# Two more weight blocks of the second layer in split halves, and zeros multiplied ahead of the first block

## The diff under test

Value block 0 and query block 2 of L2 are taken in split form. The high half of value block 0 is made by ScalarE at the last step of the first grouped attention, its low half by VectorE after the rows of the second key block. Both halves of query block 2 are made at step 0 of L2, ahead of those of query block 4. The high buffers are dealt out anew. Query block 2, now the first split query block of L2, waits for the halves of x. Eight products of zeros are issued ahead of the first weight block, into a bank that is free.

```
-FIRST_ZEROS, MORE_ZEROS = 8, 2
+FIRST_ZEROS, MORE_ZEROS, ZEROS_AHEAD = 8, 2, 8
-PLAIN_QUERIES = 4
+PLAIN_QUERIES = {"L1": (0, 1, 2, 3), "L2": (0, 1, 3), "L3": (0, 1, 2, 3)}
...
-    return block[1] == "base" and block[0] != "F3" or block[0] in ("L0", "L1") or block[:2] == ("L2", "v")
+    return block[1] == "base" and block[0] != "F3" or block[0] in ("L0", "L1") or block == ("L2", "v", 1)
...
-            ("L1", 8): named("L2", "k0"), ("L1", 9): named("L2", "k1"),
+            ("L1", 8): named("L2", "k0"), ("L1", 9): named("L2", "k1"), ("L1", 11): named("L2", "v0"),
...
-SPLIT_AT["L2", 0], SPLIT_AT["L2", 1], SPLIT_AT["L2", 2] = named("L2", "q4"), named("L2", "o0"), named("L2", "q5", "o1")
+SPLIT_AT["L2", 0], SPLIT_AT["L2", 1], SPLIT_AT["L2", 2] = named("L2", "q2", "q4"), named("L2", "o0"), named("L2", "q5", "o1")
...
-        late_ = block_ in (("L2", "k", 0), ("L2", "k", 1)) or block_[0] == "L1"
+        late_ = block_ in (("L2", "k", 0), ("L2", "k", 1), ("L2", "v", 0)) or block_[0] == "L1"
...
                         for n in split_in(lay, i):
-                            low_w(n)
+                            if STREAM[n] != ("L2", "v", 0):
+                                low_w(n)
...
             take_rows(("L2", "k", 1))
+            low_w(at("L2", "v", 0))
             attend("L2")
...
-                stream_raw(sum_bank[:, :], at("L2", "v", j), lambda c: cT32[:, c, :], True, True).then_inc(values_full, 1)
+                if native(("L2", "v", j)):
+                    stream_raw(sum_bank[:, :], at("L2", "v", j), lambda c: cT32[:, c, :], True, True).then_inc(values_full, 1)
+                else:
+                    stream(sum_bank[:, :], at("L2", "v", j), ctx_rows, True, True).then_inc(values_full, 1)
...
+            for _ in range(ZEROS_AHEAD):
+                nc.tensor.matmul(k_bank, xT[0][:, 0, :], xT[0].rearrange("p c r -> p (c r)"), start=True, stop=True)
             stream_raw(q_bank, at("L0", "q"), lambda c: xT32[:, c, :], True, False, ready=plain_of(0))
...
-                        if i < PLAIN_QUERIES:
+                        if i in PLAIN_QUERIES[lay]:
                             dense_x((lay, "q", i), phase, inside)
                         else:
-                            dense((lay, "q", i), x_rows, phase if i == PLAIN_QUERIES and not wide else None, inside)
+                            dense((lay, "q", i), x_rows, phase if i == (2 if lay == "L2" else 4) and not wide else None, inside)
```

More of the change, by code:

```diff
@@ L99, in native @@
     if block[1] == "q":
-        return block[0] == "L0" or block[2] < PLAIN_QUERIES
+        return block[0] == "L0" or block[2] in PLAIN_QUERIES[block[0]]
     if block[1] == "o":
         return block[2] not in SPLIT_OUTPUTS[block[0]]
-    return block[1] == "base" and block[0] != "F3" or block[0] in ("L0", "L1") or block[:2] == ("L2", "v")
+    return block[1] == "base" and block[0] != "F3" or block[0] in ("L0", "L1") or block == ("L2", "v", 1)
 SPLITTED = [b_ for b_ in STREAM if not native(b_)]
```

## The computation

```
q = rmsnorm_heads(layernorm(x) @ Wq.T)      # 512 -> 32 heads x 128, 8 blocks of 512 columns
k = rmsnorm_heads(ctx @ Wk.T)               # 512 -> 8 heads x 128, 2 blocks
v = ctx @ Wv.T                              # 2 blocks
x = x + softmax(q k.T / sqrt(128)) v @ Wo.T # 4096 -> 512, 8 blocks
```

## The kernel as it stood

| | before |
|---|---|
| time, median of 3 | 305.89 us (305.74 to 330.19) |
| time of the profiled execution | 306.05 us |
| span of its slowest core | 304.3 us |
| granted TensorE clock, cores | 0.999 to 1.000 |
| TensorE matmul busy | 293.0 us (96%) |
| VectorE busy | 208.4 us (69%) |
| ScalarE busy | 138.3 us (45%) |
| chain that ended last: PE, DVE, issue | 67%, 16%, 8% |

### Profiler output for the unedited kernel

The page is one execution under the profiler, slowest core; times in us unless marked ns, Lnnn a source line. Parts: engine busy times, 40 slices in busy tenths (PEclk is TensorE's granted clock), DMA queues, the critical chain, the costliest instruction groups (busy, mean ns, idle before and its releaser), DMA issues.

```text
span 304.3 us, 3972 instructions; the slowest of 8 cores (303.1 to 304.3 us)
## 1 busy us (share of the span) xinstructions
PE 293.0 (96%) x1391; PEld 182.6 (60%) x1391; DVE 208.4 (69%) x339; ACT 138.3 (45%) x262; POOL 12.1 (4%) x17
## 2 busy tenths in 40 slices
PE   8799999999999999999989999999999899999996
PEld 6344544566655445654557666666564678677885
DVE  4227324899986754457888886966249998775884
ACT  3521231364323442465746667522356635547540
POOL 1000100001111001000000000000000000000022
PEclk9999999999999999999999999999999999999999
DMA  6999999999999999999975896106999957000001
GB/s 180 278 334 302 359 322 330 333 309 354 332 324 341 328 275 284 293 283 279 255 249 187 272 255 202 60 0 184 323 266 306 295 176 251 6 0 1 2 0 34
DMA packets 11823, 69.73 MB, mean 229 GB/s; under 512 B 1446, under 2 KB 2470, under 8 KB 3996
## 3 DMA queue, kind: packets, MB, share of 16 engines
q1 hardware_dynamic: 11648, 69.34, 72.4%
q10 hardware_dynamic: 156, 0.14, 0.2%
HBM read 69.22 MB, written 0.26 MB: 228 GB/s over the span
## 4 chain that ended last, share of the span: by engine, by line
PE 67%; DVE 16%; issue 8%; ACT 4%; DMA 4%; SPq 1%; DVEq 0%; ACTq 0%
PE bank L1224 30%; PE bank L1149 6%; PE bank L1155 6%; PE bank L1162 5%; DVE w_low L758 5%; PE o_banks L1470 4%; PE bank L1307 4%; DMA w_ring<-in_w 4%; PE bank L1178 2%; PE bank L1455 2%; DVE small L1024 2%; PE bank L1480 2%; PE bank L1445 1%; ACT w_high L450 1%; DVE small L1036 1%
## 5 line engine op out<-in xcount | busy, mean ns | idle before, releaser
L758 DVE TENSOR_TENSOR w_low<-w_ring,w_high 128x2048 fp32r<-128x2048 f32 x28 | 63.9, 2288 | 8.8 <-ACT w_high L450 8.5
L450 ACT ACTIVATE w_high<-w_ring 128x1024 fp32r<-128x1024 f32 x56 | 55.6, 1048 | 0.0
L1224 PE MATMUL bank<-w_ring,oT 128*128 128x512 f32 x112 | 52.1, 599 | 1.7 <-DMA w_ring<-in_w 1.6
L1224 PE MATMUL bank<-w_ring,l_rows 128*128 128x512 f32 x112 | 51.7, 599 | 0.7 <-ACT l_rows L500 0.7
L1224 PEld LDWEIGHTS bank<-w_ring,l_rows 128*128 128x128 f32 x112 | 20.0, 190 | 21.1 <-issue 20.8
L1224 PEld LDWEIGHTS bank<-w_ring,oT 128*128 128x128 f32 x112 | 19.8, 190 | 21.0 <-issue 19.8
L504 ACT ACTIVATE qT<-bank 128x512 f32<-128x512 f32 x25 | 14.8, 593 | 33.5 <-PE bank L1307 33.4
L550 ACT ACTIVATE s_sb<-s_sb 128x256 f32<-128x256 f32 (+1 forms) x24 | 11.7, 489 | 32.4 <-DVE s_sb L1025 32.3
L1307 PEld LDWEIGHTS bank<-identity,rows 128*128 128x128 f32 x128 | 15.6, 140 | 11.6 <-issue 6.9
L1224 PE MATMUL bank<-w_ring,cT 128*128 128x512 f32 x48 | 22.4, 593 | 0.0
L1470 PE MATMUL o_banks<-pT,v 64*128 64x256 f32 (+1 forms) x96 | 19.6, 413 | 0.7 <-ACT pT L561 0.5
(11 more groups left out here) (184 smaller groups left out, 412.7 us busy)
## 6 DMA issues: line engine op xcount, KB each, us to landing
w_ring<-in_w SPq DMA_DIRECT2D x61, 1024.0 KB, 9.6
w_ring<-in_w SPq DMA_DIRECT2D x2, 512.0 KB, 6.9
packed<-in_packed SPq DMA_DIRECT2D x1, 512.0 KB, 26.3
bias_F<-in_biasF SPq DMA_DIRECT2D x2, 256.0 KB, 16.0
up_F<-in_upF SPq DMA_DIRECT2D x2, 256.0 KB, 7.9
gate_w<-in_gF SPq DMA_DIRECT2D x1, 504.0 KB, 20.1
up_F<-in_upF SPq DMA_DIRECT2D x1, 448.0 KB, 24.0
x<-in_x SPq DMA_DIRECT2D x1, 256.0 KB, 2.9
```

The source lines that it names most:

```text
L450: nc.scalar.activation(high_area(n)[:, half], ring[n % RING][:, half], ACT.Copy).then_inc(w_hi, 1)
L758: nc.vector.tensor_tensor(low_area(n), ring[n % RING][:, :], high_area(n).bitcast(F32), ALU.subtract).then_inc(w_lo, 1)
L1224: ins = nc.tensor.matmul(dst, lhs(c), w[:, c, :], start=first and c == 0, stop=last and c == KC - 1)
```

## A guess before measuring

The prediction took TensorE as busy without a gap at the opening of L2, so cheaper blocks pay only if VectorE delivers in time. Its terms: 305.9 + 0.4 + 0.1 = 306.4 us; it gave 306.3 us, range 304.6 to 307.5.

## Timing with the edit

Run time went up by 0.93%.

The changed kernel is slower: its time is 1.0093 of the time before (95% interval 1.0049 to 1.0136). From 305.9 us that is 308.7 us. The median of its own four executions is 310.12 us, which is 1.4% above the 305.74 and 305.89 us of the kernel before beside it; in the later sessions, on two chips, the kernel before had medians of 307.3 and 306.1 us, so its own time moves by half a per cent between sessions.

What follows compares the result with a forecast made beforehand.

Steps and rivals of the forecast that it cites:

- what the change takes off TensorE: Opening of L2: each block costs 2.73 us in halves, not 3.43 us; two blocks remove 1.4 us from TensorE.
- the wait for the low half of x: Query block 2 of L2: TensorE arrives at about 139 us and waits for VectorE's operation, which ends at 140.8 us.
- the 1.4 us: Opening of L2: TensorE time removed by splitting two blocks, 2 x 0.70 us, said to be spent on a new wait.
- For value block 0 both fit into idle time, and 0.7 us is won.: Opening of L2: its high half on ScalarE and low half on VectorE fill idle time; TensorE gains 0.7 us.
- of which half is taken back later, net +0.4 us: L2 behind query block 2: +0.8 us carried from VectorE's lateness, half recovered later, leaving +0.4 us.
- the zeros ahead of the first block: Kernel start: eight products cost 1.7 to 3.3 us, mostly absorbed by a 1.60 us transfer wait; 0 to +0.3 us.
- The sum: Whole kernel: 305.9 us before, +0.4 us for L2, +0.1 us for the zeros, giving 306.4 us.

## Review

### Why the prediction was wrong

The prediction was 306.3 us with 307.5 us as the upper end. The ratio puts the changed kernel at 308.7 us.

**The main cause.** Query block 2 in split form puts a second low half (2.29 us on VectorE) and a second high half (1.99 us on ScalarE) at the head of the second attention layer, and the low half of value block 0 has by then put VectorE's queue back by 0.79 us already. The gaps that VectorE had there before, 1.73 us, don't take both. With both blocks split the kernel took 1.0093 (95% interval 1.0049 to 1.0136) of the time before. With query block 2 native again and all else of the change kept it took 1.0002 (0.9969 to 1.0036), with value block 0 native again 1.0032 (1.0009 to 1.0054). The loss has two parts. VectorE and ScalarE fall behind, which lengthens the stretch from TensorE's last turn (transposition) of x ahead of this layer to the layer's fifth product of probabilities and values from 58.25 to 59.43 us. And TensorE, waiting 2.27 us for the low half of x, lost its clock on seven of the eight cores of the profiled execution: 0.50 for up to 7 us, 1.3 to 3.0 us more in that stretch. Over four executions 21 of 32 cores had a lowered mean clock. With eight products without use in the wait no core of 40 lost its clock, and the stretch was 59.4 us everywhere.

**Right: what the change takes off TensorE.** Three groups of 0.91 us in place of 3.43 us, 0.7 us for each block. With value block 0 alone split, the stretch became shorter by 0.70 us.

**Right in kind: the wait for the low half of x.** The prediction said that the split query block would wait for it, because the low half of query block 2 goes ahead of that of query block 4. It forecast some 1.8 us (from 139 to 140.8 us) and 2.27 us came: the low half of x was to start near 140.1 us and started, on the same scale, at 140.8 us, since the low half of value block 0 had put the queue back. So the step that follows failed: the block was to end near 141.7 us, about where the native one ended, with the 1.4 us just spent. On the core that kept its clock it ended 1.2 us later than the native one. The Trainium skill's page "TensorE: Matmul & The Clock Gate", section "Architectural detail: the array is 16× 32×32, not 1× 128×128", calls the queues of ScalarE and VectorE strict FIFO. The trace agrees: the operation had its input at 127.84 us and ran at 141.49 us.

**Wrong: "For value block 0 both fit into idle time, and 0.7 us is won."** This is true alone and false in company. Its low half began at 129.58 us and held the norm of query block 0 until 131.79 us, behind which ScalarE starts the next high halves. All that follows began 0.79 us later than before. With query block 2 native the later gaps took this up. With query block 2 split there were none left: query block 2 alone costs 0.40 us, both cost 1.2 us. I had costed each block against the same gaps.

**Wrong: "of which half is taken back later, net +0.4 us".** The prediction carried 2.3 us of lateness less 1.5 us of gaps, 0.8 us. For query block 2 alone that was on the high side: the gaps are 1.73 us, and with value block 0 native the stretch was longer by 0.40 us. With value block 0 ahead of it, it was too low: 0.79 us late at the start, 2.20 us of a further low half, less 1.73 us of gaps, is 1.26 us. And nothing is taken back. The norm of query block 3 comes 1.22 us late and the fifth product of probabilities and values 1.2 us late. In the rest of L2 there was little to take it from: between 165 and 187 us TensorE was busy for 21.6 of 22 us in the kernel before, and VectorE for 17.9 us.

**Missing, and the largest term: the clock.** The wait was priced at its own length. On the slowest core of the profile it cost another 3.0 us: behind the wait the last four products of query block 2 took 2.08 and not 1.20 us, the turn of its rows 1.06 and not 0.60 us, and value block 1 5.34 and not 3.60 us. The Trainium skill's page "TensorE: Matmul & The Clock Gate", section "What's actually happening", gives this gate two states, 1.2 and 2.4 GHz, and says of the point of the change that it varies from run to run. The trace agrees: windows show 1.00 or 0.50, or a mean of the two where it changed within them, and one core kept 1.00 through the same wait of 2.29 us.

**Right on most cores: the zeros ahead of the first block.** They were to be absorbed by the wait for the transfers, at 0 to 0.3 us. They take about 2 us, fill that wait, and without them the kernel was no faster (1.0108 against 1.0093). But on one of the 48 traced cores of the kernels with them they took 3.78 us, and the first block started at 13.89 us where its neighbours started between 9.6 and 10.5 us. The time is that of the slowest core, so one such core sets it.

**The sum.** Its terms add up to 306.4 us, and 306.3 us was given; that decides nothing. The stretch should have carried 1.2 us and not 0.4 us, and on top of that the fall of the clock.

**What moving the wait showed.** With the low half of x made first, or with the halves of query block 4 made a step later, no wait for the low half of x was left, and the stretch was still 59.3 to 59.5 us. Such moves only changed which wait ends last and how often the clock falls: 10 of 32 and 3 of 48 cores. So the one wait in the trace isn't the cause of the 1.2 us; VectorE, in the order of its program, had by then no idle time left but 0.60 us inside each norm (and one of 0.21 us). Another order that fills those wasn't tried.

**Open.** With the zeros ahead and query block 2 native no core of 64 showed a low clock, and with value block 0 native none of 72, where the kernel before had 27 of 208. The zeros may be what protects the clock; they weren't run alone, and no trace at hand shows where the kernel before lost it. They may also be what makes a single core late at full clock: this was seen with query block 2 native in three executions of eight (306.6 to 306.8 us, where all other cores were at 304.3 us or under) and in none of 26 of the kernel before, and the one traced core with slow zeros was in another kernel, that with the low half of x first.

### What to carry to other kernels

Work taken off the busiest engine and given to a helper has to be costed on the helper's queue, in program order, and for all parts of a change together: two additions that each fit into the same gaps don't both fit. If moving an operation removes a wait but the time stays, look at the helper's whole queue and not at the wait; here only less work in it shortened the stretch. A wait of TensorE has a second price, the clock behind it, that can be larger than the wait and differs between cores. Eight products without use inside the wait held the clock here and cost nothing in the stretch, as they ended before the data came.

### What the runs showed of the hardware

- An idle time of 2.3 us behind a long busy stretch was enough to take the clock from 2.4 to 1.2 GHz on most cores, though not on all: on seven of eight in the trace of the changed kernel and on six of eight in that without the zeros ahead. By the mean clock of each core it was 21 of 32 and 23 of 32. With an idle time of 0.8 us none of 72 cores had a low clock. With two of 0.6 and 1.0 us, whose ends lie 1.65 us apart, 10 of 32 had one, and with one of 1.08 us, 3 of 48.
- Eight products that took 1.99 us of a wait of 2.3 us were enough to hold it on 40 of 40 cores.
- The clock stayed at 0.50 for up to 7 us although TensorE had work again from 142.23 us on.
- The same eight products of zeros near the start took 2.10 to 2.12 us on 47 traced cores and 3.78 us on one, while the clock column showed 1.00 on it.
